# Degree and norm off GpSimd's small operations, scaled rows of x and their low part made by GpSimd

**Profiler page.** The page is one execution under the profiler, slowest core; times in us unless marked ns, Lnnn a source line. Parts: engine busy times, 40 slices in busy tenths (PEclk is TensorE's granted clock), DMA queues, the critical chain, the costliest instruction groups (busy, mean ns, idle before and its releaser), DMA issues.

```text
span 301.0 us, 3062 instructions; the slowest of 8 cores (289.1 to 301.0 us)
## 1 busy us (share of the span) xinstructions
PE 235.1 (78%) x1091; PEld 188.7 (63%) x1091; DVE 190.4 (63%) x295; ACT 135.1 (45%) x180; POOL 91.4 (30%) x114
## 2 busy tenths in 40 slices
PE   0749579984599988994676886996999999994960
PEld 0736357863478866783555675884888887873940
DVE  1488888579777897950795969582145755315451
ACT  0479889917589396440669531140122320210110
POOL 6044444043557551010543995034000000000000
PEclk9978899998979999998597998999899998999895
DMA  6999996899884877853013900409100000000001
GB/s 157 319 332 328 343 347 201 274 349 345 300 304 143 277 256 273 309 191 123 0 52 97 321 24 0 139 0 308 78 0 2 0 0 0 2 0 1 0 8 74
DMA packets 14246, 47.24 MB, mean 157 GB/s; under 512 B 1424, under 2 KB 5520, under 8 KB 9872
## 3 DMA queue, kind: packets, MB, share of 16 engines
q1 hardware_dynamic: 13776, 44.35, 43.6%
q0 software_dynamic: 448, 2.62, 2.3%
HBM read 46.44 MB, written 0.52 MB: 156 GB/s over the span
## 4 chain that ended last, share of the span: by engine, by line
PE 30%; DVE 23%; POOL 16%; issue 12%; DMA 12%; ACT 5%; SPq 0%; POOLq 0%; DVEq 0%; ACTq 0%
PE acc L1317 10%; DVE t_stage L876 9%; DMA t_stage<-adj_t 9%; PE acc L1343 6%; POOL deg_pow L512 4%; POOL deg L510 3%; POOL w_prod L523 3%; DMA e_rows<-adj,e_get 3%; POOL deg L508 3%; PE acc L1401 3%; PE acc L1308 2%; DVE v_lo L777 2%; PE acc L1263 2%; POOL dinv_s L516 2%; ACT v_hi L598 2%
## 5 line engine op out<-in xcount | busy, mean ns | idle before, releaser
L1263 PE MATMUL acc<-v_hi,now_hi 128*128 128x512 f32 x128 | 58.2, 454 | 34.9 <-DVE v_lo L777 34.9
L1263 PEld LDWEIGHTS acc<-v_hi,now_hi 128*128 128x128 f32 x128 | 28.3, 221 | 45.8 <-issue 39.4
L1263 PE MATMUL acc<-v_lo,now_hi 128*128 128x512 f32 x128 | 56.6, 442 | 0.0
L872 DVE SCALAR_TENSOR_TENSOR t_stage<-t_stage,rs,rs_row 128x1024 f32<-128x1024 f32 x32 | 39.6, 1280 | 0.4
L1263 PE MATMUL acc<-v_hi,kept 128*128 128x512 f32 x96 | 38.0, 395 | 0.3 <-ACT held L613 0.3
L1263 PE MATMUL acc<-v_lo,kept 128*128 128x512 f32 x96 | 37.5, 390 | 0.0
L876 DVE SCALAR_TENSOR_TENSOR t_stage<-a_stage,t_stage 128x2048 f32<-128x2048 f32 x14 | 32.0, 2286 | 5.1 <-DMA t_stage<-adj_t 5.0
L508 POOL TENSOR_SCALAR deg<-row_sums 128x1 f32<-128x1 f32 x16 | 9.8, 614 | 82.3 <-DVE t_stage L876 70.6
L1263 PEld LDWEIGHTS acc<-v_lo,now_hi 128*128 128x128 f32 x128 | 28.3, 221 | 6.3
L585 ACT CAST now_hi<-t_stage 128x1024 fp32r<-128x1024 f32 x16 | 16.8, 1048 | 24.4 <-DVE t_stage L872 19.1
L1317 PE MATMUL acc<-z_hi,c_hi 128*128 128x512 f32 x64 | 26.3, 410 | 0.0
(11 more groups left out here) (224 smaller groups left out, 459.4 us busy)
## 6 DMA issues: line engine op xcount, KB each, us to landing
t_stage<-adj_t SPq DMA_DIRECT2D x16, 1024.0 KB, 9.5
a_stage<-adj SPq DMA_DIRECT2D x14, 1024.0 KB, 7.4
x_tile<-x SPq DMA_DIRECT2D x16, 256.0 KB, 9.7
own_rows<-adj SPq DMA_DIRECT2D x2, 1024.0 KB, 10.1
own_cols<-adj_t SPq DMA_DIRECT2D x2, 1024.0 KB, 5.8
w_early<-w_seq SPq DMA_DIRECT2D x1, 1024.0 KB, 12.3
w_raw<-w_seq SPq DMA_DIRECT2D x1, 1024.0 KB, 7.3
wo_raw<-w_out SPq DMA_DIRECT2D x1, 1024.0 KB, 5.4
```

Source lines behind the costliest of these rows:

```text
L872: nc.vector.scalar_tensor_tensor(out=t, in0=t, scalar=rs[:, one], in1=rs_row[:, half_cols(half)], op0=ALU.mult, op1=ALU.mult).then_inc(sca ...
L1263: mm = nc.tensor.matmul(acc[:, j, :], rows[:, j * P:(j + 1) * P], v[:, k, :], start=(first and n == 0), stop=(last and n == 1))
```

**Old kernel.**

- time, median of 3 runs: 303.22 us (301.4 to 303.84)
- profiled execution, its own time: 302.75 us
- span of its slowest core: 301.0 us (all cores 289.1 to 301.0)
- PE busy: 235.1 us, 78%
- DVE (VectorE) busy: 190.4 us, 63%
- ACT (ScalarE) busy: 135.1 us, 45%
- POOL (GpSimd) busy: 91.4 us, 30%
- moved by DMA: 47.24 MB

**Reference program.**

```python
def _L0_gnn_ref(x, A):                        # D = 512, N = 2048, first graph layer
    def adjacent_mat(adj):
        adj = adj + jnp.eye(adj.shape[0], dtype=adj.dtype)
        deg = jnp.sum(adj, axis=1)
        dinv = jnp.where(deg > 0, deg ** (-0.5), 0.0)
        return dinv[:, None] * adj * dinv[None, :]
    adj = adjacent_mat((A + A.T) * 0.5)
    y = Coefficient2 @ adj                    # Coefficient2 is the layer's adjacency argument
    return y @ x

x = _layernorm(x + _L0_gnn_ref(x, adj, adj))
# second layer, _L1_gnn_ref: seq = x @ W_seq in 16 heads, score1 = seq.a1, score2 = seq.a2,
# leaky_relu, + (1 - adj) * -65500, softmax over neighbours, @ seq, @ W_out + b_out, elu
x = _layernorm(x + _L1_gnn_ref(x, adj, W_seq, a1, a2, W_out, b_out))
```

**Modification.** The degree comes from one VectorE operation, already scaled: with `rs_sq = 1/diag` and `half_sq = rs_sq/2`, `row_sums * half_sq + rs_sq` to the power -0.5 is what the product with `root` gave. GpSimd takes that power, multiplies the block of x in place by it, and, after ScalarE has copied the result to `v_hi`, subtracts to make `v_lo`. The sum of the norms over the partitions becomes a matmul with a tile of ones into a PSUM bank and a copy by ScalarE. `w_seq` is loaded earlier, its products are made beside blocks 4 to 7 (`WA_AT` 7 to 4) instead of 7 to 10, and VectorE's side work (`beside`) changes places.

```diff
-WA_AT = 7
+WA_AT = 4
@@ sync
-                if k == 5:
+                if k == WA_AT - 1:
                     sp.dma_start(w_early[:], w_v).then_inc(w_in, 16)
@@ gpsimd
+            def rest_v(k):
+                pool.wait_ge(vhi_ready, k + 1)
+                nc.gpsimd.tensor_tensor(v_lo[:, k, :], x_tile[k % 4][:], v_hi[:, k, :].bitcast(F32), ALU.subtract).then_inc(v_ready, 1)
...
             for k in range(NB):
                 one = slice(k, k + 1)
-                pool.wait_ge(summed, k + 1)
-                nc.gpsimd.tensor_scalar(deg[:, one], row_sums[:, one], 0.5, 1.0, ALU.mult, ALU.add).then_inc(deg_ready, 1)
-                pool.wait_ge(deg_ready, 2 * k + 1)
-                nc.gpsimd.tensor_scalar(deg[:, one], deg[:, one], TINY, None, ALU.max).then_inc(deg_ready, 1)
-                pool.wait_ge(deg_ready, 2 * k + 2)
-                nc.gpsimd.tensor_tensor(deg_pow[:, one], deg[:, one], exps[:, 0:1], ALU.pow).then_inc(pow_ready, 1)
-                if k == 0:
-                    pool.wait_ge(roots_ready, 1)
-                pool.wait_ge(pow_ready, k + 1)
-                nc.gpsimd.tensor_tensor(dinv_s[:, one], deg_pow[:, one], root[:, one], ALU.mult).then_inc(scale_ready, 1)
+                pool.wait_ge(deg_ready, k + 1)
+                nc.gpsimd.tensor_tensor(dinv_s[:, one], deg[:, one], halves[:, 0:1], ALU.pow).then_inc(scale_ready, 1)
+                pool.wait_ge(scale_ready, k + 1)
+                pool.wait_ge(x_in[k % 4], 16 * (k // 4 + 1))
+                nc.gpsimd.tensor_scalar(x_tile[k % 4][:], x_tile[k % 4][:], dinv_s[:, one], None, ALU.mult).then_inc(x_scaled, 1)
+                rest_v(k)
...
-                if k == 12:
-
-                    pool.wait_ge(norm_ready, 1)
-                    nc.gpsimd.partition_all_reduce(norm_sq[:, H:2 * H], norm_sq[:, 0:H], P, SUM).then_inc(norm_sum, 1)
-                if k == 13:
-                    pool.wait_ge(norm_got, 1)
-                    nc.gpsimd.tensor_tensor(far[:, 1:2], far[:, 0:1], exps[:, 1:2], ALU.pow).then_inc(norm_pow, 1)
+            pool.wait_ge(norm_got, 1)
+            nc.gpsimd.tensor_tensor(far[:, 1:2], far[:, 0:1], halves[:, 1:2], ALU.pow).then_inc(norm_pow, 1)
@@ scalar
             def lead_v(k):
-                act.wait_ge(scale_ready, k + 1)
-                act.wait_ge(x_in[k % 4], 16 * (k // 4 + 1))
+                act.wait_ge(x_scaled, k + 1)
                 if k == 12:
                     act.wait_ge(wa_ready, 2 * CT)
-                nc.scalar.activation(v_hi[:, k, :], x_tile[k % 4][:], ACT.Copy, scale=dinv_s[:, k:k + 1]).then_inc(vhi_ready, 1)
+                nc.scalar.copy(v_hi[:, k, :], x_tile[k % 4][:]).then_inc(vhi_ready, 1)
...
                 if k == HB - 1:
                     hold(1)
+                    act.wait_ge(norm_turned, 1)
+                    nc.scalar.copy(norm_sq[:, H:2 * H], norm_bank).then_inc(norm_sum, 1)
@@ vector
-            def rest_v(k):
-                dve.wait_ge(vhi_ready, k + 1)
-                nc.vector.scalar_tensor_tensor(out=v_lo[:, k, :], in0=x_tile[k % 4][:], scalar=dinv_s[:, k:k + 1],
-                                               in1=v_hi[:, k, :].bitcast(F32), op0=ALU.mult, op1=ALU.subtract).then_inc(v_ready, 1)
...
+            step(nc.vector.tensor_scalar(half_sq[:], rs_sq[:], 0.5, None, ALU.mult))
...
-            beside = {4: lambda: best(0), 5: lambda: best_at(0), 6: lambda: best(1), 8: lambda: best_at(1), 11: square_norms,
-                      13: take_norm, 14: bounds}
+            beside = {WA_AT + CT: square_norms, 9: lambda: best(0), 10: lambda: best_at(0), 11: lambda: best(1), 13: lambda: best_at(1),
+                      NB - 2: take_norm, NB - 1: bounds}
...
                 if k - 1 in behind:
                     add_diag(k - 1)
-                    rest_v(k - 1)
...
                 dve.wait_ge(summed, k + 1)
+                nc.vector.tensor_scalar(deg[:, one], row_sums[:, one], half_sq[:, one], rs_sq[:, one], ALU.mult, ALU.add).then_inc(deg_ready, 1)
                 scale(now)
+                dve.wait_ge(deg_ready, k + 1)
                 scale(1 - now)
...
                 if k not in behind:
                     add_diag(k)
-                    rest_v(k)
@@ tensor
                     if first:
                         make_room(i, j)
+                    if first and i == 2 and j == HB - 1:
+                        pe.wait_ge(norm_ready, 1)
+                        nc.tensor.matmul(norm_bank, ones_f[:], norm_sq[:, 0:H], start=True, stop=True).then_inc(norm_turned, 1)
+                        pe.wait_ge(norm_sum, 1)
```

More of the change, by code:

```diff
@@ L12 @@
 AX = mybir.AxisListType
-SUM = bass.bass_isa.ReduceOp.add
 CORES = 8
@@ L160, in graph_kernel @@
         wa_part = [at(f"wa_{n}", 201 * K + 512 * i, [P, CT, 2 * H], F32R) for i, n in enumerate(("hi", "lo"))]
+        ones_f = at("ones_f", 201 * K, [P, P])
         used = {"first": 203 * K, "second": 202 * K}
@@ L179, in graph_kernel @@
         rs_sq = little("rs_sq", [P, NB])
-        root = little("root", [P, NB])
+        half_sq = little("half_sq", [P, NB])
         diag_hi = little("diag_hi", [P, NB], F32R)
@@ L190, in graph_kernel @@
         norm_sq = little("norm_sq", [P, 2 * H])
-        exps = little("exps", [P, 4])
+        minus_one = little("minus_one", [P, 1])
+        halves = little("halves", [P, 2])
         spare_row = little("spare_row", [P, EB])
@@ L230, in graph_kernel @@
         pick_pairs, pick_rows, ps_nodes = ps_pick[:, 256:256 + 2 * MORE], ps_pick[:, 0:OB * P], ps_pick[:, 0:(OB + 1) * P]
+        norm_bank = acc[:, HB - 1, 0:H]
         got, got_s2 = [acc[:, b, :] for b in (4, 5, 7)], acc[:, 0, 0:(OB + 1) * H].rearrange("p (g h) -> p g h", h=H)
@@ L259, in graph_kernel @@
         diag_here, root_step, rs_pow, rs_made = sem("diag_here"), sem("root_step"), sem("rs_pow"), sem("rs_made")
-        rs_turned, rs_kept, roots_ready = sem("rs_turned"), sem("rs_kept"), sem("roots_ready")
+        rs_turned, rs_kept = sem("rs_turned"), sem("rs_kept")
         summed, scaled = sem("summed"), sem("scaled")
-        deg_ready, pow_ready, dinv_ready, scale_ready = sem("deg_ready"), sem("pow_ready"), sem("dinv_ready"), sem("scale_ready")
+        deg_ready, dinv_ready, scale_ready = sem("deg_ready"), sem("dinv_ready"), sem("scale_ready")
         now_ready, kept_ready, squared, checked = sem("now_ready"), sem("kept_ready"), sem("squared"), sem("checked")
         diag_ready = sem("diag_ready")
-        vhi_ready, v_ready = sem("vhi_ready"), sem("v_ready")
+        x_scaled, vhi_ready, v_ready = sem("x_scaled"), sem("vhi_ready"), sem("v_ready")
         wprod_ready, wa_ready = sem("wprod_ready"), sem("wa_ready")
@@ L270, in graph_kernel @@
         chi_ready, clo_ready = sem("chi_ready"), sem("clo_ready")
-        pick_step, norm_ready, norm_sum, norm_got = sem("pick_step"), sem("norm_ready"), sem("norm_sum"), sem("norm_got")
+        pick_step, norm_ready, norm_turned, norm_sum, norm_got = sem("pick_step"), sem("norm_ready"), sem("norm_turned"), sem("norm_sum"), sem("norm_got")
         pairs_at, pairs_listed, pairs_kept, pair_got = sem("pairs_at"), sem("pairs_listed"), sem("pairs_kept"), sem("pair_got")
@@ L275, in graph_kernel @@
         pair_scored, pair_weighed = sem("pair_scored"), sem("pair_weighed")
-        norm_pow, mask_ready, counted, needed_ready = sem("norm_pow"), sem("mask_ready"), sem("counted"), sem("needed_ready")
+        mask_ready, counted, needed_ready = sem("mask_ready"), sem("counted"), sem("needed_ready")
+        norm_pow = sem("norm_pow")
         spots_summed, onehot_ready, listed, list_ready = sem("spots_summed"), sem("onehot_ready"), sem("listed"), sem("list_ready")
@@ L322, in __init__ @@
                 self.again_step = sem("way_again_step")
+                self.deg_again = sem("way_deg_again")
+                self.deg_powed = sem("way_deg_powed")
                 self.again_in = sem("way_again_in")
@@ L482, in _ @@
             nc.gpsimd.memset(ones_bf[:], 1.0).then_inc(consts, 1)
[L483 to L486, removed]
+            nc.gpsimd.memset(ones_f[:], 1.0).then_inc(consts, 1)
+            nc.gpsimd.memset(minus_one[:], -1.0).then_inc(consts, 1)
+            nc.gpsimd.memset(halves[:, 0:1], -0.5).then_inc(consts, 1)
+            nc.gpsimd.memset(halves[:, 1:2], 0.5).then_inc(consts, 1)
+            pool.wait_ge(consts, 6)
             nc.gpsimd.affine_select(out=ident[:], in_=ident[:], compare_op=ALU.not_equal, fill=1.0, base=0,
@@ L497, in _ @@
             nc.gpsimd.iota(node_j[:, :, 1], [[0, XB]], base=0, channel_multiplier=1, allow_small_or_imprecise_dtypes=True).then_inc(consts_made, 1)
+            def rest_v(k):
+                pool.wait_ge(vhi_ready, k + 1)
+                nc.gpsimd.tensor_tensor(v_lo[:, k, :], x_tile[k % 4][:], v_hi[:, k, :].bitcast(F32), ALU.subtract).then_inc(v_ready, 1)
             pool.wait_ge(root_step, 1)
-            nc.gpsimd.tensor_tensor(rs_first[:], diag_low[:], exps[:, 0:1].to_broadcast([P, NB]), ALU.pow).then_inc(rs_pow, 1)
```

(38 more changed lines are left out.)

**Effect.** The edit cost 2.4% of the run time.

The changed kernel takes 310.86 us (309.97 to 311.61), the kernel before 303.89 us on the same chips: 1.024 times the time, 95% interval 1.0205 to 1.0274. It is slower, where 292.5 us was forecast.

The account below looks back on a forecast made before the run. Adjacency loads and TensorE share the pace to about 119 us, then GpSimd's reduction leaves a hole. 13.1 - 1.9 - 1.5 + 1 = 10.7 us saved, 303.2 to 292.5 us, range 287 to 299.

Parts of the forecast that it names:

- The reduction of the norms holds up blocks 13 to 15: Blocks 13 to 15: GpSimd's waits around the norm reduction delay block 13's degree, then VectorE and TensorE; removing it saves 13.1 us.
- a little clock: TensorE behind the hole, at a granted clock of 0.73: no longer starving, it gets back about 1 us.
- The 13.1 us: Block 13: its degree comes about 13.1 us late behind GpSimd's reduction; this leaves the path to the last v_lo.
- The new chain: Block 15: GpSimd's changed operations, low part and a possible wait put about 1.9 us back on the path.
- the 1.44 us assumed: GpSimd's new operation on 128x512: taken as 1.44 us, the price of the nearest one.
- the wait behind VectorE's second scaling: Block 15, GpSimd: a possible wait, included in the about 1.9 us, with no size of its own.
- The bounds ahead of block 15's diagonal: Block 15: the norm bounds, now ahead of its diagonal, add an estimated 1.5 us.
- VectorE's relief pays for GpSimd's slower chain: Earlier blocks: VectorE loses v_lo and the wait for v_hi, which should pay for GpSimd's slower chain; nothing counted.
- GpSimd's large operations could make VectorE wait: Blocks 8 to 15: VectorE stands for GpSimd's two 1.44 us operations, time about 309 us; given little, slower overall 0.05.
- 23 us more: The rival's cost over blocks 8 to 15: 8 x 2.9 = 23 us, before taking off 6 and 10.7.

**Why the prediction was wrong.**

The main cause of the slower time is an order of work that the prediction did not cost. GpSimd's products for the norms stand, in blocks 4 to 7, behind its new work on the rows of x, and VectorE sums each product before it may turn to the next block. It stands 21.2 us for them (mean of the cores), where it stood 7.6 us before. From block 4's row sum to block 13's it takes 90.1 us instead of 84.4. With the products moved ahead of that work, and nothing else changed, it takes 84.1 us, and the time fell from 310.9 to 304.9 us, 0.9994 of the kernel before (0.9967 to 1.0021). The second cause is the bounds of the scores, moved to the end of block 15: with them back in block 14 the time fell from 310.9 to 308.2 us, and with both repairs to 301.5 us, which is 0.9889 of the kernel before (0.9841 to 0.9936).

Step by step:

- *The reduction of the norms holds up blocks 13 to 15, and taking it away saves about 13 us and a little clock.* Right in kind, too large in size. With only the norm made by a matmul and a copy, the kernel took 294.7 us where the kernel before took 305.1 us beside it, 0.9645 of before (0.9584 to 0.9707), 10.8 us on 304. The 13.1 us were the degree's delay on the slowest core, which has the longest hole. The step from block 13's row sum to 14's fell by 11.3 us there (18.6 to 7.3) and by 9.2 us as the mean of the cores (16.6 to 7.3). In the changed kernel it fell to 9.3 us only; one of VectorE's searches (2.28 us) now stands in block 13. The granted clock from 143 to 165 us rose from 0.84 to 0.91 (means of the cores) as forecast; no run shows whether that is worth the 1 us.
- *The new chain costs about 1.9 us on block 15.* Right: the last `v_lo` is there 9.1 us after its row sum starts instead of 7.3 (160.4 - 151.3 and 156.4 - 149.1). The multiplication shows 2.12 us on the page, not the 1.44 us assumed. Where no scaling ran beside it, with the products moved ahead, it took 1.57 us; the other 0.5 us or so is the wait behind VectorE's second scaling that the prediction had allowed for.
- *The bounds ahead of block 15's diagonal add 1.5 us.* Mis-sized. Between the last `v_lo` and the first z (VectorE's first operation on TensorE's sums behind the blocks) lie 7.7 us instead of 1.3. The prediction summed the bounds' own operations. It missed that their root waits for the last `v_lo` on GpSimd (4.0 us of idle VectorE), and that what follows then falls beside GpSimd's subtraction of `c_lo`: an operation on 16 columns took 4.57 us instead of 0.18. With the root and the bounds put back, the first z came 5.7 us earlier and the time fell by 2.7 us, or 4.4 by the ratios to the kernel before; VectorE then waits 2.8 us for TensorE's last products.
- *For the earlier blocks, VectorE's relief pays for GpSimd's slower chain; nothing is counted.* This step failed, and it decided the outcome. VectorE lost its wait for `v_hi`, but got a longer one for the products. The diff showed both halves: the products behind the subtraction in GpSimd's loop, and VectorE's wait for them in the middle of its own. GpSimd's power, multiplication, wait for ScalarE's copy, subtraction and first product take 1.54 + 2.11 + 0.73 + 1.27 + 1.27 us and 0.1 us of gaps, 7.0 us, of which 2.3 us run beside VectorE's scaling: the rest is the 4.7 us that VectorE stood. Block 7's `v_lo`, for which TensorE and then ScalarE and VectorE wait, comes 10.0 us later than before (90.0 and 80.0); with the products moved ahead it comes 5.6 us sooner, and block 13's row sum, the last `v_lo` and the first z each come 5.4 us sooner. Block 4 is also 5.4 us late (46.3 against 40.9), since 1 MB of weights is now loaded with block 3, while the transfers still set the pace. With that load moved alone, the kernel with the new norm went from 294.7 to 296.4 us; the intervals overlap, so this loss is likely, not shown.
- *On the other side, GpSimd's large operations could make VectorE wait.* This rival, with a time of about 309 us, was given little, because GpSimd was seen to wait for VectorE. That 310.9 us was measured is chance: the changed kernel's scaling takes 43.1 us instead of 39.6, not 23 us more. Both kinds of wait occur: whichever operation starts second waits. With the new norm and with the degree and the rows of x changed, the products ahead of them and everything else in the old order, VectorE's scaling took 52.0 us instead of 39.7, in part because the products then ran beside it, and the time was 296.7 us against 294.7 with the new norm alone. So the mutual waits are real, but the cost at the end is of some 2 to 3 us, with intervals that overlap, and not the 23 us that the rival would have needed.

In ratios to the time before: the norm alone -3.5%, all of the change +2.4%, so the rest costs 6%. Both repairs give back 3.5% (1.024 to 0.9889), the rows of x and the degree with the products back in blocks 7 to 10 cost 1.1%, the early load about 0.85%; the intervals of the last two overlap with that of the norm alone. That leaves about half a per cent, less than the intervals are wide. In the traces it is 2.9 us of the last `v_lo`, of which about 2.5 us are there at block 7's, where the products now stand in blocks 4 to 7; no run isolates it.

The Trainium skill, in "SBUF — State Buffer", section "Who interferes with whom", says that VectorE and GpSimd share a port pair which one instruction holds to its end while the other blocks, also for a VectorE instruction with two SBUF inputs against a GpSimd instruction that reads SBUF. The trace agrees, both ways round: the operation on 16 columns blocked for the 4.57 us of GpSimd's subtraction, and GpSimd's power on one column, 0.57 us alone, took 1.54 us beside the scaling. The Trainium skill, in "GPSIMD Engine Reference", section "2.1 Instruction dispatch", states about 6 us of code loading, with no instruction in the profile, at the first call of a freshly loaded GpSimd function. The trace shows gaps with no instruction in them, and longer ones: 9.9 us ahead of the reduction and 11.6 us behind it on the slowest core. What fills them no run here shows.

**What to carry to other kernels.**

When an engine gets more work, look at everything that stands behind it in that engine's queue, and who waits for that in the middle of its own loop; an idle share of 70% says nothing about this. A side result that another engine will consume in order belongs ahead of the long chain, and even there it takes its time from the chain behind it: here block 7's `v_lo` gained 5.6 us, where VectorE's row sums had gained 12.1. A consumer placed a block later is the other way; it was not tried. And test the parts apart: here one small part, the norm by a matmul, was worth 3.5% by itself and the bundle lost 2.4%.

**What the runs showed of the hardware.**

- One GpSimd reduction over the partitions (0.44 to 1.90 us in the trace, by core) stood between two gaps of 8.1 to 10.4 and 9.2 to 11.7 us, so that 19 to 23 us lay between GpSimd's operations on either side; some 10 us of that was idle without the reduction too, as block 13's row sum was not there (9.76 us on core 4 with the new norm alone). A TensorE matmul of 128x16 (0.27 us each of two) and a ScalarE copy (0.17 us) gave the same sum.
- An operation of VectorE on 16 columns, 0.18 us alone, took 4.57 us when it started 0.04 us behind a GpSimd operation on 2048 columns.
- The scaling of two halves by VectorE took 2.47 us alone and 4.34 us with GpSimd's products beside it, so moving GpSimd's work into VectorE's busy time is not free.
